# A recurrent kernel on one core: h in halves, the spike from what is left, and a shorter DVE loop

## What was changed

The scan, the tanh of c and h are each done as two operations, one for each half of the 256 units, with semaphores of their own, and the f product waits for each half of h separately. The second half's scan and tanh of c lie in g's PSUM bank, so that g waits for the halving of c. POOL leaves `left` = threshold - wy - decay in place of drive; the spike is rec > left, one operation, and u is computed behind it. The x products have PSUM columns of their own; I moves to the second step of a chunk, F and O come together in the third. DVE's operation for f c first waits for tanh of f and then for the chunk's other signals. DVE's loop holds 7 chunks in place of 28, and its code is shifted by an alignment at its start. Many semaphores count by TICK = 2 a step.

```diff
+TICK = 2
+CHUNK = TICK * STEPS
-DVE_CHUNKS, DVE_FIRST, ACT_CHUNKS = 28, 3, 8
+DVE_CHUNKS, DVE_FIRST, ACT_CHUNKS = 7, 3, 8
+DVE_SLOT = 104
...
-        it_ps, c_tanh = unit_ps[:, 0:HB], unit_ps[:, 2 * HB:2 * HB + KB]
+        it_ps, c_tanh = unit_ps[:, 0:HB], pair_ps[:, :, 2 * HB:2 * HB + BATCH]
-        scan_flat = unit_ps[:, HB:HB + 3 * KB]
-        scan = scan_flat.rearrange("p (m s) -> p m s", s=3)
+        scan_flat = pair_ps[:, :, HB:HB + 3 * BATCH]
+        scan = scan_flat.rearrange("p k (b s) -> p k b s", s=3)[:, :, :, 2]
...
+        y_ps, f_seed, o_seed = (yfo_ps[:, HB * n:HB * (n + 1)] for n in range(3))
+        g_seed, i_seed = (gi_ps[:, HB * n:HB * (n + 1)] for n in range(2))
...
         def pe_next(pe, s, t0):
             if s == 0:
-                pe.wait_ge(x_doubled, t0 + 2 * STEPS)
-                pe.wait_ge(i_taken, t0 + STEPS)
-                pe_x(gi_ps, G, (0,))
+                pe.wait_ge(i_taken, w0 + CHUNK)
+                pe.wait_ge(g_turned, w0 + CHUNK)
+                pe.wait_ge(x_doubled, w0 + 2 * CHUNK)
+                pe_x(g_seed, G, (0,))
             if s == 1:
-                pe_x(gi_ps, G, (1,)).then_inc(g_multiplied, STEPS)
-                pe.wait_ge(wy_ready, t0 + STEPS)
-                pe_x(yfo_ps, F).then_inc(f_multiplied, STEPS)
+                pe_x(g_seed, G, (1,)).then_inc(g_multiplied, CHUNK)
+                pe_x(i_seed, I).then_inc(i_multiplied, CHUNK)
             if s == 2:
-                pe.wait_ge(f_taken, t0 + STEPS)
-                pe_x(yfo_ps, O).then_inc(o_multiplied, STEPS)
-                pe.wait_ge(g_turned, t0 + STEPS)
-                pe_x(gi_ps, I).then_inc(i_multiplied, STEPS)
+                pe.wait_ge(wy_ready, w0 + CHUNK)
+                pe_x(f_seed, F)
+                pe_x(o_seed, O).then_inc(fo_multiplied, CHUNK)
...
-            pe.wait_ge(h_ready, t + 1)
-            product(f_ps, ROWS, lambda k: h_left(slot, k, at), wh_sb, False, F).then_inc(f_summed, 1)
+            for k, signal in enumerate((h0_ready, h1_ready)):
+                pe.wait_ge(signal, t + 1)
+                last = product(f_ps, ROWS, lambda k: h_left(slot, k, at), wh_sb, False, F, halves=(k,))
+            last.then_inc(f_summed, TICK)
...
+            if s > 0:
+                pe.wait_ge(forget_parts, TICK * t + 1)
             product_unit(g_ps, lambda k: h_of(slot)[:, k, :], wh_sb, G, slice(at, at + BATCH)).then_inc(ig_parts, 1)
...
+            if lstm and slot == STEPS - 2:
+                dve_c()
+            dve.wait_ge(rec_summed, t + TICK)
             turn(rec[:, :, :], rec_ps).then_inc(u_parts, 1)
-            if lstm:
+            if lstm and slot != STEPS - 2:
                 dve_c()
-            nc.vector.tensor_tensor(by_half(u[:, :]), rec[:, :, 0:BATCH], by_half(drive[:, :]),
-                                    ALU.add).then_inc(u_ready, 1)
-            dve.wait_ge(u_ready, vv + 2)
-            nc.vector.tensor_scalar(spikes[:, :, slot, :], by_half(u[:, :]),
-                                    THRESHOLD, None, ALU.is_gt).then_inc(s_ready, 1)
+            nc.vector.tensor_tensor(spikes[:, :, slot, :], rec[:, :, 0:BATCH], by_half(left[:, :]),
+                                    ALU.is_gt).then_inc(s_ready, 1)
+            nc.vector.scalar_tensor_tensor(out=by_half(u[:, :]), in0=rec[:, :, 0:BATCH], scalar=THRESHOLD,
+                                           in1=by_half(left[:, :]), op0=ALU.add,
+                                           op1=ALU.subtract).then_inc(u_ready, 1)
...
+            dve.wait_ge(forget_parts, t + TICK)
             if spiking and s == 0:
...
-            dve.wait_ge(forget_parts, 2 * (t + 1))
             nc.vector.scalar_tensor_tensor(out=scan_add[:, :, 2], in0=tf[:, :], scalar=1.0, in1=c_half[:, :],
...
-            nc.vector.tensor_tensor_scan(scan_flat, mul_line, add_line,
-                                         0.0, ALU.mult, ALU.add).then_inc(c_ready, 1)
+            for k, signal in enumerate((c0_ready, c1_parts)):
+                lanes = slice(3 * BATCH * k, 3 * BATCH * (k + 1))
+                nc.vector.tensor_tensor_scan(scan_flat[:, k, :], mul_line[:, lanes], add_line[:, lanes],
+                                             0.0, ALU.mult, ALU.add).then_inc(signal, 1)
...
-            dve.wait_ge(h_parts, 2 * (t + 1))
-            nc.vector.scalar_tensor_tensor(out=h_of(s + 1), in0=gate_o, scalar=1.0, in1=by_half(c_tanh),
-                                           op0=ALU.add, op1=ALU.mult).then_inc(h_ready, 1)
+            for k, (parts, signal) in enumerate(((h_parts, h0_ready), (c1_parts, h1_ready))):
+                dve.wait_ge(parts, t + TICK)
+                nc.vector.scalar_tensor_tensor(out=h_of(s + 1, k), in0=gate_o[:, k, :], scalar=1.0, in1=c_tanh[:, k, :],
+                                               op0=ALU.add, op1=ALU.mult).then_inc(signal, 1)
...
-                act.wait_ge(c_ready, t + 1)
-                nc.scalar.activation(c_tanh, scan[:, :, 2], ACT.Tanh, scale=0.5).then_inc(h_parts, 1)
+                for k, (ready, count, signal) in enumerate(((c0_ready, t + 1, h_parts), (c1_parts, TICK * t + 1, c1_parts))):
+                    act.wait_ge(ready, count)
+                    nc.scalar.activation(c_tanh[:, k, :], scan[:, k, :], ACT.Tanh, scale=0.5).then_inc(signal, 1)
...
-            nc.gpsimd.tensor_tensor(by_half(drive[:, :]), by_half(decay[:, :]),
-                                    wy[:, :, BATCH * slot:BATCH * (slot + 1)], ALU.add).then_inc(u_parts, 1)
+            if slot == 0:
+                nc.gpsimd.tensor_tensor(by_half(rest[:, :]), threshold[:, :, 0:BATCH], by_half(decay[:, :]),
+                                        ALU.subtract).then_inc(rest_ready, STEPS)
+                pool.wait_ge(rest_ready, v + STEPS)
+                pool.wait_ge(wy_ready, TICK * v + 2 * CHUNK)
+                nc.gpsimd.tensor_tensor(by_half(left[:, :]), by_half(rest[:, :]), wy[:, :, 0:BATCH],
+                                        ALU.subtract).then_inc(u_parts, 1)
+                nc.gpsimd.tensor_tensor(left_wy[:, :, :], threshold[:, :, :], wy[:, :, 0:ROWS],
+                                        ALU.subtract).then_inc(wy_left, STEPS)
+            else:
+                nc.gpsimd.tensor_tensor(by_half(left[:, :]), left_wy[:, :, BATCH * slot:BATCH * (slot + 1)],
+                                        by_half(decay[:, :]), ALU.subtract).then_inc(u_parts, 1)
...
+            nc.vector.addr_align(256, offset=DVE_SLOT, max_nops=0)
             nc.vector.memset(idle_bf[:, :], 0.0).then_inc(idle_ready, 1)
```

More of the change, by code:

```diff
@@ L113, in build @@
         rec = sb("rec", [128, HALVES, C])
-        drive = sb("drive", [128, KB])
+        threshold = sb("threshold", [128, HALVES, ROWS])
+        left_wy = sb("left_wy", [128, HALVES, ROWS])
+        rest = sb("rest", [128, KB])
+        left = sb("left", [128, KB])
         decay = sb("decay", [128, KB])
@@ L141, in last_h, with h_of @@
             return s if s else STEPS
-        def h_of(slot):
-            return h_pad[:, slot, :, PAD:PAD + BATCH]
+        def h_of(slot, k=slice(0, HALVES)):
+            return h_pad[:, slot, k, PAD:PAD + BATCH]
         h_chunk = h_pad[:, 1:STEPS + 1, :, PAD:PAD + BATCH].rearrange("p s k b -> p k s b")
@@ L195, in build @@
         scan_parts = sem("scan_parts")
-        c_ready = sem("c_ready")
+        c0_ready, c1_parts = sem("c0_ready"), sem("c1_parts")
         h_parts = sem("h_parts")
-        h_ready = sem("h_ready")
+        h0_ready, h1_ready = sem("h0_ready"), sem("h1_ready")
         y_ready = sem("y_ready")
@@ L204, in build @@
         decay_ready = sem("decay_ready")
+        rest_ready = sem("rest_ready")
+        wy_left = sem("wy_left")
         u_parts = sem("u_parts")
@@ L260, in pe_y @@
         def pe_y(pe, t0):
-            pe.wait_ge(y_ready, t0 + STEPS)
-            pe.wait_ge(o_turned, t0 + STEPS)
-            product(yfo_ps, ROWS, lambda k: y_new[:, k, :], wt_sb, True).then_inc(wy_summed, STEPS)
+            w0 = TICK * t0
+            pe.wait_ge(f_taken, w0 + CHUNK)
+            pe.wait_ge(o_turned, w0 + CHUNK)
+            pe.wait_ge(y_ready, w0 + CHUNK)
+            product(y_ps, ROWS, lambda k: y_new[:, k, :], wt_sb, True).then_inc(wy_summed, CHUNK)
         def pe_next(pe, s, t0):
+            w0 = TICK * t0
@@ L285, in pe_rec @@
+                pe_x(f_seed, F)
+                pe_x(o_seed, O).then_inc(fo_multiplied, CHUNK)
+        def pe_rec(pe, s, t, lstm=True):
+            pe.wait_ge(s_ready, t + 1)
             if lstm:
-                pe.wait_ge(forget_parts, 2 * (vv + LAG + 1))
-            product(rec_ps, BATCH, lambda k: spikes[:, k, (s - 2) % STEPS, :], v_sb, True).then_inc(rec_summed, 1)
+                pe.wait_ge(forget_parts, TICK * (t + 1))
+            product(rec_ps, BATCH, lambda k: spikes[:, k, (s - 2) % STEPS, :], v_sb, True).then_inc(rec_summed, TICK)
@@ L314, in turn_wy, with dve_spike @@
         def turn_wy():
```

(189 more changed lines are left out.)

86 lines of the change are left out of this document (34 added, 52 removed).

## The computation

```python
def step(carry, xw_t):                       # LSTM; xw = x @ Wx + b
    prev_h, prev_c = carry
    a = xw_t + prev_h @ Wh
    i, f, o = sigmoid(a_i), sigmoid(a_f), sigmoid(a_o)
    g = tanh(a_g)
    next_c = f * prev_c + i * g
    next_h = o * tanh(next_c)
    return (next_h, next_c), next_h
x = x + lstm(x)
def step(carry, wx_t):                       # spiking layer; wx = x @ W.T
    ut, st = carry
    ut = a * (ut - st) + (1 - a) * (wx_t + st @ Vz)
    st = ut > 1.0
    return (ut, st), st
x = x + spikes(x)
```

## The kernel as it stood

| what | value |
|---|---|
| median of 3 runs | 1928.39 us (1928.14 to 1928.61) |
| profiled execution | 1928.98 us, span 1927.2 us |
| PE busy | 1802.0 us (94%) |
| PE weight loads busy | 1620.0 us (84%) |
| DVE busy | 1654.2 us (86%), 10009 instructions |
| ACT busy | 935.6 us (49%) |
| POOL busy | 952.2 us (49%) |
| chain that ended last | PE 63%, DVE 20%, ACT 12%, issue 4% |
| granted TensorE clock, mean | 0.994 of full |

### Profiler output for the unedited kernel

The page is one execution under the profiler, slowest core; times in us unless marked ns, Lnnn a source line. Parts: engine busy times, 40 slices in busy tenths (PEclk is TensorE's granted clock), DMA queues, the critical chain, the costliest instruction groups (busy, mean ns, idle before and its releaser), DMA issues.

```text
span 1927.2 us, 310684 instructions
## 1 busy us (share of the span) xinstructions
PE 1802.0 (94%) x135384; PEld 1620.0 (84%) x135384; DVE 1654.2 (86%) x10009; ACT 935.6 (49%) x5636; POOL 952.2 (49%) x4369
## 2 busy tenths in 40 slices
PE   8999999999999999999999999999999999999998
PEld 7888888888888888888888888888888888888887
DVE  5888888888888888888888888888888888888887
ACT  3454445444444444444444445444544454445443
POOL 4444444444445444544454445444545454444444
PEclk8999999999999999999999999999999999999999
DMA  2000000000000000000000000000000000000000
GB/s 73 3 3 3 3 3 3 3 3 3 3 3 2 3 3 3 2 3 3 3 3 3 3 3 3 3 3 3 2 3 2 3 2 3 2 3 3 3 3 3
DMA packets 75000, 8.62 MB, mean 4 GB/s; under 512 B 73984, under 2 KB 74112, under 8 KB 74624
## 3 DMA queue, kind: packets, MB, share of 16 engines
q1 hardware_dynamic: 74736, 7.38, 2.8%
q10 hardware_dynamic: 144, 0.20, 0.0%
HBM read 5.45 MB, written 2.10 MB: 4 GB/s over the span
## 4 chain that ended last, share of the span: by engine, by line
PE 63%; DVE 20%; ACT 12%; issue 4%; DMA 0%; DVEq 0%; SPq 0%; POOLq 0%
PE f_ps L217 14%; PE o_ps L227 13%; PE pair_ps L227 10%; PE i_ps L217 8%; PE rec_ps L217 7%; PE yfo_ps L251 5%; DVE h_pad L368 5%; ACT to L436 5%; ACT pair_ps L439 4%; DVE rec_ps L332 4%; DVE pair_ps L334 3%; PE gi_ps L251 3%; ACT f_ps L434 3%; PE yfo_ps L217 2%; DVE spikes L326 2%
## 5 line engine op out<-in xcount | busy, mean ns | idle before, releaser
L217 PE MATMUL f_ps<-wh_sb,h_pad 128*8 128x64 f32 x16384 | 421.5, 220 | 107.3 <-DVE h_pad L368 100.4
L227 PE MATMUL o_ps<-h_pad,wh_sb 128*32 128x2 f32 x32768 | 483.3, 174 | 1.7 <-issue 1.7
L227 PE MATMUL pair_ps<-h_pad,wh_sb 128*32 128x2 f32 x32768 | 465.1, 172 | 0.0
L227 PEld LDWEIGHTS pair_ps<-h_pad,wh_sb 128*32 128x32 f32 x32768 | 430.8, 111 | 0.1
L217 PE MATMUL rec_ps<-v_sb,spikes 128*2 128x64 f32 x16464 | 419.8, 219 | 4.7 <-issue 1.9
L426 ACT ACTIVATE tf<-rec_ps 128x4 f32<-128x4 f32 x1024 | 177.3, 173 | 500.6 <-DVE rec_ps L332 500.6
L217 PE MATMUL i_ps<-wh_sb,h_pad 128*8 128x64 f32 x16384 | 418.0, 219 | 0.0
L217 PEld LDWEIGHTS f_ps<-wh_sb,h_pad 128*8 128x8 f32 x16384 | 235.7, 89 | 207.9 <-DVE h_pad L368 198.1
L227 PEld LDWEIGHTS o_ps<-h_pad,wh_sb 128*32 128x32 f32 x32768 | 397.6, 108 | 2.0 <-issue 1.8
L462 POOL TENSOR_TENSOR drive<-decay,wy 128x4 f32<-128x4 f32 x1024 | 206.7, 202 | 170.6 <-DVE wy L312 73.3
L217 PEld LDWEIGHTS i_ps<-wh_sb,h_pad 128*8 128x8 f32 x16384 | 285.7, 90 | 0.0
(11 more groups left out here) (83 smaller groups left out, 2354.6 us busy)
## 6 DMA issues: line engine op xcount, KB each, us to landing
x_load<-x SPq DMA_DIRECT2D x257, 8.0 KB, 1.6
out<-out_unit SPq DMA_DIRECT2D x256, 8.0 KB, 1.4
wx_sb<-wx SPq DMA_DIRECT2D x1, 1024.0 KB, 4.8
wh_sb<-wh SPq DMA_DIRECT2D x1, 1024.0 KB, 7.0
eye_sb<-eye SPq DMA_DIRECT2D x1, 256.0 KB, 3.3
v_raw<-v SPq DMA_DIRECT2D x1, 256.0 KB, 3.6
noteye_sb<-noteye SPq DMA_DIRECT2D x1, 256.0 KB, 4.7
wt_raw<-wt SPq DMA_DIRECT2D x1, 256.0 KB, 4.9
```

The costliest lines, as they stand in the source:

```text
L217: last = nc.tensor.matmul(ps[C * j:C * j + rows, 0:HB], left(k), w[:, k, lo:lo + HB], start=start and k == 0, stop=k == HALVES - 1, skip_g ...
L227: last = nc.tensor.matmul(ps[C * j:C * (j + 1), m, cols], w[:, k, lo:lo + C], right(k), start=start and m == 0 and k == 0, stop=k == HALVE ...
```

## Expected

A chain through four engines (scan, tanh of c, h, f) was taken to set the step, DVE close behind. Saving 0.05 to 0.06 us a step over 1024 steps, 1928.4 less about 60 gave 1868 us, range 1826 to 1920.

## Timing with the edit

New time over old: 0.9962, so close to no change.

The changed kernel takes 1920.97 us (median of 6 runs, 1920.04 to 1921.79) against 1928.27 us of the kernel before on the same chip: a ratio of 0.9962, 95% interval 0.9949 to 0.9975. It is faster by 0.4%, 7.3 us, where 60 us were forecast. The profiled span went from 1927.2 to 1919.2 us, and DVE from 10009 instructions to 12058.

The account below looks back on a forecast made before the run.

Parts of the forecast that it names:

- half of f is worth about 0.10 us, and that half now runs ahead: f product on TensorE: i follows f by 0.23 us, so running half of f early takes about 0.10 us off.
- net 0.05 to 0.06 us a step: Whole step path: half of f running ahead, less the later second h, saves 51 to 61 us over 1024 steps.
- the second half's delay: h on DVE: its second half is ready about 0.04 us later than the whole h was.
- 30 to 40 ns less: Scan on DVE: 6 elements in place of 12 save an estimated 0.03 to 0.04 of its 0.19 us.
- a shorter DVE loop costs 0 to 10 us by turning 36 times: DVE's loop: turning 36 times rather than 9 was expected to cost 0 to 10 us.
- The second scan follows the first by 0.09 us: Scans on DVE: the second should start about 0.08 us behind the first, as DVE's next operation did behind h.
- the feared case of one scan behind the other: Second scan waits for first's end, some 0.15 us; 0.03 us a step added, about 1958 us; chance of slower 0.17.
- The one-operation spike: Spike on DVE: 36.7 us of waiting on u go, u leaves the path, and the two added DVE operations fit.
- the x products' lost waits: x products for F and O: lost transpose waits, a few hundredths in two of four steps, hidden or small gain.

## Looking back

### Why the forecast had the sign right and the size wrong

**The main cause.** With scan, tanh, h and f whole again and all else of the change kept, the kernel took 1930.0 us against 1921.0, and the usual step (the median distance from one h to the next, away from the ends of chunks) went back from 1.826 to 1.845 us. So the halves are the gain, and it is 0.02 us a step: the first half of h comes nearly that much sooner than the whole h came, 0.40 us behind its scan in place of 0.42, and f follows it at nearly the same distance as ever (0.211 us, 0.215 before). Over the 1007 steps clear of start and end that is 20.1 us. Of these 11.9 us were given back in late steps, those longer than the usual one, and 8 us are left.

**The step that failed: "half of f is worth about 0.10 us, and that half now runs ahead", net 0.05 to 0.06 us a step.** The sum set half of f (0.10 us) against the second half's delay (0.04 us) and booked the difference. But a half that runs ahead can save no more than the time by which its own input is early, since i is next on TensorE and comes 0.23 us behind the first matmul of f, before and after. The rest of the half's lead only hides that the second half of h comes 0.09 us later. With the first matmul of f made to wait for both halves the steps were 0.18 us longer, about half of it the second half's lag. By the forecast's own numbers the bound was 0.04 us; measured it was 0.02, because a scan of half the length takes 179 ns in place of 192, not 30 to 40 ns less, which no row of the kernel before had sized. The operations here are almost all fixed cost: tanh of half the width took 157 ns in place of 158, h 156 in place of 159. The Trainium skill, page "VectorE: DVE Perf Modes", section "The TRN2 errata — SBUF-src ops pay a fixed extra latency per instruction", says that operations of VectorE and ScalarE which read from SBUF pay a fixed cost for each instruction on top, which weighs less the larger the operand. The scan, whose inputs lie in SBUF, agrees so far that half its elements took off 13 of 192 ns; how much of the rest is that extra cost, no run here shows.

**The second step: a shorter DVE loop costs 0 to 10 us by turning 36 times.** As a comparison of loop lengths the sign was wrong: the changed kernel with the loop at 28 chunks took 1949.1 us, 28 us more, with 130 packets of instructions fetched for DVE in place of 9 and 2.15 us of waiting for issue at a turn. The Trainium skill, page "Runtime: NRT & Kernel Launch", section "Instruction fetch mechanics", says that a taken branch whose target is outside the current two-page window forces a fetch before execution can go on; the packets and the wait agree. What the forecast priced was the step from before, where 28 chunks of lighter DVE code lost 6.6 us in late steps; now the turns (0.20 us each) and one late place in the body (0.105 us) lose 36 times 0.30, some 11 us. Counted from the kernel before, that is about 4 us more, inside the 0 to 10. The late place is the shift's doing: with the alignment taken out the kernel took 1914.3 us, 6.7 us less than with it.

**Not foreseen: the ends of chunks, some 7 us.** As such they cost nothing before and nothing with h whole. In about half of them TensorE's loop turn is not through when h comes, f starts up to 0.03 us late, and the scan meets the start of x_seed, POOL's doubling of the next chunk's x, and mostly takes 0.03 to 0.04 us longer. This is read from the trace; the attempt to remove it, a TensorE loop of two chunks, took 4498 us, with 18.9 MB of instructions fetched in place of 0.10, so it is not shown by an experiment.

**What held.** The second scan follows the first by 0.09 us, as forecast from the spacing of DVE's operations, so the feared case of one scan behind the other, 1958 us (0.03 us over 1024 steps make it nearer 1959), did not come. The one-operation spike does make the room: in all, DVE stood idle ahead of f's transpose for 6.2 us in the kernel before, for 92.3 us with the rest of the change and h whole, and for 12.5 us with the halves, which use the room up. With the spike made from u and h in halves, the kernel took 2044.3 us, as the transpose of f then waits for DVE. That the x products' lost waits (52.2 us of waiting on wy before) bring no more than a small gain also held: with h whole they and all the rest together bring nothing that can be measured. They were not tried alone.

**Open.** Which places of DVE's code the late operations are tied to, and why, was not separated; nor why TensorE's loop turn ends late at some ends of chunks and not at others. When f waits for both halves (2.007 us a step, 0.18 more), the part beyond the second half's lag of 0.09 us is seen in the trace: the second wait is an instruction of its own on TensorE, and the first weight load of f begins 0.08 us behind it. No run took that wait out alone.

### What to carry to other kernels

When an operation is cut so that its consumer can start on the first part, book only the time by which the first part is early, at most; the rest of the overlap pays for the later second part. Let each part of the consumer carry its own wait: both waits in front of one matmul cost more here than the lag of the later one. With tiny operands halves cost nearly as much as wholes, so first make sure that the engine that must run both has the room. After a gain of a few hundredths of a microsecond a step, look at the steps that are longer than the usual one: loop turns, code places and collisions that had been hidden can take most of it back, and they can be seen by position in the loop.

### What was unexpected of the hardware

Code places and loop lengths moved a kernel without a change of its operations: 1914 us without a shift, 1921 with it, 1949 with a four times longer DVE loop, and 4498 us with TensorE's loop twice as long. How a DVE operation met the start of a POOL operation changed its length: the first scan took 0.21 to 0.22 us in place of 0.178 when POOL's x_seed had begun 0.005 to 0.02 us ahead of it, but the whole scan took its usual 0.19 us in the kernel with h whole, where x_seed had begun 0.09 us ahead. In the kernel before, the spike did the same: 0.24 us where a POOL operation had begun up to 0.01 us ahead of it, 0.17 us otherwise. Of two waits in front of one matmul, one stood as an instruction of its own (0.051 us), and the first weight load came 0.076 us behind its start.
